# Token sums in larger sets, and z's silu ahead of the decay exponentials, in a one-core vision block

**Trace summary.** How to read it: one execution, slowest core, us unless ns; L and a number is a source line. 1 busy time by engine, 2 the same in 40 slices (tenths; PEclk the granted TensorE clock), 3 DMA queues, 4 the chain that set the end, 5 groups by cost and what they waited for, 6 DMA issues and landing times.

```text
span 129.1 us, 2481 instructions
## 1 busy us (share of the span) xinstructions
PE 117.5 (91%) x902; PEld 93.4 (72%) x902; DVE 67.2 (52%) x230; ACT 53.9 (42%) x135; POOL 39.9 (31%) x66
## 2 busy tenths in 40 slices
PE   5969999999989996998988999999999999999930
PEld 2324557887868764887865757999999999999930
DVE  1299980552998995677761767638333033111130
ACT  4144433802444998865223484002714522541300
POOL 7200000220395360002420006772656643433050
PEclk9999999999999999999999999999999999999998
DMA  3999999999999999992004000377651311200010
GB/s 43 393 405 395 331 341 273 280 327 315 307 306 296 299 312 289 289 290 84 0 0 127 0 0 19 99 103 153 146 98 28 57 26 31 45 9 0 4 34 20
DMA packets 13287, 21.23 MB, mean 164 GB/s; under 512 B 1752, under 2 KB 9290, under 8 KB 13274
## 3 DMA queue, kind: packets, MB, share of 16 engines
q1 hardware_dynamic: 11978, 18.95, 48.2%
q0 software_dynamic: 1152, 1.93, 8.1%
q10 hardware_dynamic: 144, 0.17, 0.8%
HBM read 19.51 MB, written 1.97 MB: 166 GB/s over the span
## 4 chain that ended last, share of the span: by engine, by line
PE 67%; DVE 12%; ACT 9%; DMA 4%; issue 2%; POOL 1%; SPq 1%; POOLq 0%; DVEq 0%
PE ps L1411 12%; PE ps L1146 9%; PE ps L1398 8%; PE ps L1381 6%; PE ps L1100 6%; PE ps L1402 5%; PE ps L1362 4%; DVE arena L835 4%; DMA arena<-wtok_dram 4%; PE ps L1370 2%; PE ps L1309 2%; PE ps L1357 1%; DVE arena L759 1%; DVE arena L896 1%; ACT arena L623 1%
## 5 line engine op out<-in xcount | busy, mean ns | idle before, releaser
L692 ACT ACTIVATE arena<-ps,b 128x128 f32<-128x128 f32 x48 | 13.3, 375 | 27.9 <-PE ps L1402 27.9
L449 POOL TENSOR_TENSOR rstd<-var,minus_half 128x2 f32<-128x2 f32 x8 | 5.5, 698 | 45.9 <-DVE var L781 24.1
L1411 PE MATMUL ps<-w,arena 128*128 128x192 f32 x96 | 17.0, 328 | 0.0
L1069 DVE SCALAR_TENSOR_TENSOR arena<-ps,arena 128x192 f32<-128x192 f32 x8 | 3.4, 419 | 25.2 <-PE ps L1411 21.3
L1411 PEld LDWEIGHTS ps<-w,arena 128*128 128x128 f32 x96 | 15.4, 190 | 0.2
L1146 PEld LDWEIGHTS ps<-arena 128*128 128x128 f32 (+1 forms) x64 | 10.2, 189 | 6.8 <-DVE arena L759 4.7
L1146 PE MATMUL ps<-arena 128*128 128x193 f32 (+1 forms) x64 | 13.5, 343 | 1.1 <-DVE arena L759 1.0
L759 DVE SCALAR_TENSOR_TENSOR arena<-arena,vec 128x192 f32<-128x192 f32 (+1 forms) x31 | 12.5, 418 | 1.6 <-ACT arena L562 0.7
L509 POOL DMA_INDIRECT out<-arena,tok_w x8 | 8.0, 1005 | 16.6 <-DVE arena L1069 16.6
L1398 PE MATMUL ps<-xr,w1a 128*128 128x128 f32 x96 | 12.0, 275 | 0.0
L494 POOL DMA_INDIRECT arena<-expert_rows,tok_u x8 | 7.9, 982 | 13.2 <-DVE tok_u L996 11.1
(11 more groups left out here) (184 smaller groups left out, 187.9 us busy)
## 6 DMA issues: line engine op xcount, KB each, us to landing
w<-w_dram SPq DMA_DIRECT2D x9, 576.0 KB, 13.0
w1a<-w1a_dram SPq DMA_DIRECT2D x9, 384.0 KB, 11.1
arena<-wtok_dram SPq DMA_DIRECT2D x7, 480.0 KB, 6.9
w1b<-w1b_dram SPq DMA_DIRECT2D x18, 96.0 KB, 11.1
arena<-xT_dram SPq DMA_DIRECT2D x6, 256.0 KB, 8.6
win<-win_dram SPq DMA_DIRECT2D x1, 676.5 KB, 12.2
token_base<-h SPq DMA_DIRECT2D x4, 96.5 KB, 3.0
expert_rows<-u SPq DMA_DIRECT2D x1, 384.0 KB, 2.6
```

The lines of the kernel that those rows point to most:

```text
L692: last = act.activation(hT[:, j % 2, f * P:(f + 1) * P], ps[:, l1_bank(j, f), l1_cols(f)], ACT.Gelu, bias=bias[:, f:f + 1])
L1411: last = mm(ps[:, 4 + j % 2, 0:D], hT[:, j % 2, f * P:(f + 1) * P], w2[:, expert(j), f], start=(f == 0), stop=(f == FC - 1))
```

**Old kernel.**

| what | before |
|---|---|
| median time (3 runs, 131.03 to 131.2) | 131.05 us |
| profiled execution: its own time, its span | 131.03 us, 129.1 us |
| TensorE busy | 117.5 us (91%) |
| VectorE busy | 67.2 us (52%) |
| ScalarE busy | 53.9 us (42%) |
| GpSimd busy | 39.9 us (31%) |
| chain that ended last | PE 67%, DVE 12%, ACT 9%, DMA 4% |
| mean granted clock of TensorE | 0.995 |

**Task.**

```python
tokens = patchify(shifted_concat(x), 16)                  # 512 tokens of 3840 values
h = layernorm(tokens, gamma, beta) @ W + b                # token stage, 512 x 192
# state-space block on u = layernorm(h)
z, xBC, dt = split(u @ W_in.T);  dt = softplus(dt + dt_bias)
x, B, C = split(silu(conv(xBC)))
L = exp(segsum(A * dt))                                   # decays, per head, 64 x 64
y = einsum(C, B, L, x * dt) + x * D_param
y = y * silu(z)                                           # the gating
h = h + (y * rsqrt(mean(y * y) + 1e-5) * norm_w) @ W_out.T
# mixture of 9 experts on layernorm(h): common expert 0 plus the routed one
h = h + moe(layernorm(h))
```

**Patch.** The beta sums run as sets of chunks 0; 1 and 2; 3 and 4; 5, 6 and 7. The squared-pixel and gamma sums of chunks 4 to 7 run together ahead of the last projection, squares first. In the state-space block ScalarE runs the three silu of z ahead of the four exponentials. The segment sums have four banks: 4, 0, then 3 once the C-B products have been masked, then 5 once the first silu of z has read it. The first half's outputs move to banks 6 and 7, which the other silu have read. A semaphore `cb_masked` takes the place of a generic one.

```diff
--- before.py
+++ after.py
@@ -35,8 +35,8 @@
 TAPS = 4
 XB = (1, 2, 1, 2)
 ZB = (5, 6, 7)
-SB = (4, 0, 4, 0)
-YB = ((3, 4), (1, 2))
+SB = (4, 0, 3, 5)
+YB = ((6, 7), (1, 2))
 OB = (0, 6, 3, 4)
 SUMS = (5, 7)
 TURN = (5, 7)
@@ -58,6 +58,7 @@
 
 
 WARM = 3
+BETAS = {0: (0,), 2: (1, 2), 4: (3, 4), KT - 1: (5, 6, 7)}
 TB = (1, 2, 5, 6)
 LN1 = ((1, 2), (5, 7))
 LAST = 96
@@ -282,6 +283,7 @@
         seg_ready = sem("seg_ready")
         decay_ready = sem("decay_ready")
         cb_ready = sem("cb_ready")
+        cb_masked = sem("cb_masked")
         x_turned = sem("x_turned")
         dcol_ready = sem("dcol_ready")
         skip_ready = sem("skip_ready")
@@ -644,10 +646,10 @@
                 act.wait_ge(seg_ready, i + 1)
                 act.activation(E[:, i], ps[:, SB[i], 0:DI], ACT.Exp).then_inc(decay_ready, 1)
 
+            for c in range(DC):
+                silu_z(c)
             for i in range(TILES):
                 decay(i)
-            for c in range(DC):
-                silu_z(c)
             def square_gated(half):
 
                 for c in range(DC):
@@ -861,8 +863,9 @@
 
             dve.wait_ge(cb_ready, 1)
             cumb = cum.unsqueeze(1).to_broadcast([P, TILES, SEQ])
-            link(dve.tensor_tensor(GTm[:], ps[:, 3, 0:TILES * SEQ].rearrange("p (t l) -> p t l", l=SEQ), cumb,
-                                   ALU.mult))
+            dve.tensor_tensor(GTm[:], ps[:, 3, 0:TILES * SEQ].rearrange("p (t l) -> p t l", l=SEQ), cumb,
+                              ALU.mult).then_inc(cb_masked, 1)
+            dve.wait_ge(cb_masked, 1)
 
             def mix(i):
 
@@ -1161,18 +1164,15 @@
             pe.wait_ge(seen_ready, 1)
             pe.wait_ge(sums_blanked, 1)
             for t in range(KT - 1):
-                beta_sums((t,))
+                if t in BETAS:
+                    beta_sums(BETAS[t])
                 project(t, (0, 1))
                 if t == QUADS:
                     gamma_sums(range(QUADS))
                     square_sums(range(QUADS), 0)
-                if t > QUADS:
-                    gamma_sums((t - 1,))
-                    square_sums((t - 1,), 0)
-            beta_sums((KT - 1,)).then_inc(beta_rows_ready, 1)
-            gamma_sums((KT - 2,))
-            square_sums((KT - 2, KT - 1), 0).then_inc(square_rows_ready, 1)
-            gamma_sums((KT - 1,)).then_inc(gamma_rows_ready, 1)
+            beta_sums(BETAS[KT - 1]).then_inc(beta_rows_ready, 1)
+            square_sums(range(QUADS, KT), 0).then_inc(square_rows_ready, 1)
+            gamma_sums(range(QUADS, KT)).then_inc(gamma_rows_ready, 1)
             project(KT - 1, (0, 1)).then_inc(projected, 1)
             token_squares(0)
             pe.wait_ge(gamma_rows_copied, 1)
@@ -1261,8 +1261,10 @@
             def segments(i):
 
                 pe.wait_ge(stairs_ready, i + 1)
-                if i >= 2:
-                    pe.wait_ge(decay_ready, i - 1)
+                if i == 2:
+                    pe.wait_ge(cb_masked, 1)
+                if i == 3:
+                    pe.wait_ge(zs_ready, 1)
                 mm(ps[:, SB[i], 0:DI], strict, segr[:, i], start=True, stop=True).then_inc(seg_ready, 1)
 
             def turn_x(i):
@@ -1329,11 +1331,10 @@
             turn_x(2)
             turn_x(3)
             pe.wait_ge(skip_ready, DC)
-            pe.wait_ge(decay_ready, 3)
+            pe.wait_ge(zs_ready, DC)
             skip_term(0)
             ssd(0)
             ssd(1)
-            pe.wait_ge(decay_ready, TILES)
             pe.wait_ge(xdt_ready, TILES)
             skip_term(1)
             ssd(2)
```

**Predicted.** The prediction took the kernel to be bound by chains of waits without slack in the token and segment stages. It summed 131.05 - 0.14 (token sums) - 0.38 (segment stage) to about 130.55 us, between 130.1 and 131.1.

**After the run.** Change in run time: -0.58%.

| | before | after |
|---|---|---|
| median | 131.05 us (131.03 to 131.2) | 130.27 us (130.03 to 130.69) |
| ratio, 95% interval | | 0.9942 (0.9913 to 0.997) |
| profiled execution: its own time, its span | 131.03, 129.1 us | 130.69, 128.6 us |

A forecast was written before the change was run, and what follows sets the result against it.

The forecast's parts named there:

- the token sums: Token stage: projecting chunk 6 as soon as its weights are there starts chunk 7's near 21.27 instead of 21.41, 0.14 us gained.
- the segment stage: State-space block up to the first gating: z's silu ahead of the exponentials lets gating start about 0.38 us earlier.
- postponed sums fill the tail: Token stage: sums put off until between the last two projections, 1,408 columns in 2.5 us, leave nearly no gain.
- The strongest way to the other side: Token stage: larger beta sets pack no better than single ones, tail grows 0.8 us, kernel 131.4 us; slower given 0.11.
- six operations "of about 0.53": Segment stage: VectorE's first mix, three more mixes and two products by dt, from near 52.5 to the gating at 55.7.
- The removed load is mostly paid back by the later first mix: Segment stage: the table load saved, 1.28 us, is mostly lost because VectorE's first mix waits from 50.93 until near 52.5.

**Why the prediction was right, and which term was mis-sized.**

The prediction was 130.55 us, in a range of 130.1 to 131.1, and faster as the likeliest outcome; 130.27 was measured. The direction and both places, the token sums and the segment stage, were right, and one term was too small. Some luck was in it: by the traces the two places gave 0.52 us in the forecast and 1.02 as found, and with either place changed alone the medians fell by 0.17 and 0.87, together 1.04. Taken from 131.05 that is about 130.0, just below the range; the time of 130.27 lies inside it because the runs of the changed kernel came out some 0.25 us slower than its parts add up to.

**The main cause.** The kernel is faster because z's silu no longer stands at the end of ScalarE's path to the first gating (VectorE's product of y and silu of z): counted from the last projection of the first half's tokens, the gating came 0.88 us sooner, after 33.80 us instead of 34.68. Before, that path was the convolution's silu, the load of Exp's table, four exponentials with gaps (2.71 us from 50.41 to 53.12), a second table load (1.30), z's silu (1.58), gating at 56.09. After, z's silu comes right behind the convolution's, whose table is loaded already; the exponentials follow one load, VectorE's first mix (its product of decays and masked C-B products) starts 0.53 us behind the start of the first of them (52.27 to 52.80), and the gating waits for VectorE's six operations from there on, 2.81 us. Of the exponentials' 2.71 all but 0.53, that is 2.18, and a load (1.30) left the path, 2.81 took their place, and smaller differences around z's silu, 0.21 together, make up the rest of 0.88. With the token sums of before put back, the kernel took 130.16 us against 131.03; with the new order but only two banks for the segment sums, and TensorE's other work put ahead of the third and fourth, 130.06. With the token sums alone changed, the gating took 34.68 us as before.

**Token sums: 0.14 predicted, 0.14 found.** The prediction sized a set of sums by its fullest column group, 0.17 us plus 1.67 ns a column, fitted on two figures of before (832 columns in 1.56 us, 384 in 0.81). The new tail, the sums between the last two projections, of 1,408 columns took 2.47 us where that gives 2.52, and a set of 768 held TensorE for 1.38 (10.88 to 12.26) where it gives 1.45. That postponed sums fill the tail was right: by part 5 of the two pages the same 80 products kept TensorE busy for 7.8 us instead of 9.1, but while VectorE still makes weights TensorE now stands idle longer, 0.95, 0.23 and 0.18 us ahead of three projections, against 0.22 once before. The exact agreement is in part luck: with the late start of 0.54 taken off, chunk 6's projection ended 0.05 us later than forecast, and the tail was 0.05 shorter. The token part alone took 130.86 us against 131.03, ratio 0.999 (0.9979 to 1.0001): not told from nothing by the time, but the four traces with the larger sets give 14.11 or 14.12 us to the last projection, the three without 14.25 or 14.26.

**The strongest way to the other side did not come.** It held that larger sets would pack no better than single ones, which would add 0.8 us to the tail and bring 131.4; the tail came within 0.05 of what was reckoned.

**Segment stage: 0.38 predicted, 0.88 found.** The mis-sized term is VectorE's run from the first mix to the gating: six operations "of about 0.53", 3.2 us. They took 2.81. The duration of one, 0.55, is not the distance at which they start, 0.47; a row of before already showed two mixes in 1.02 us (54.35, L871), that is 0.55 + 0.47. This is 0.39 of the 0.50 that were missing. The rest, 0.11, lies in z's silu: it started 0.54 us after the start of the convolution's last silu (48.87 to 49.41), where the prediction put it at the place of the old table load, 0.65 after it.

**"The removed load is mostly paid back by the later first mix"** was right in mechanism and too strong in size. Counted from the last projection the first mix came 1.47 us later (29.52 us before, 30.99 after), and VectorE stood idle for 1.56 us ahead of it; but before, it had waited behind its first mix too, 1.45 us for TensorE's turns of x, and from that mix to the gating it was 5.16 us. With two of its products by dt moved into that wait, the gating came 0.72 us sooner still and the kernel took 129.49 us against 131.0.

**What the added banks did.** Nothing beyond the order, once silu came first: with two banks for the segment sums and TensorE's other work put ahead, ScalarE's gaps of 0.71 and 0.15 us returned, and VectorE, busy with its own run, never met them. In the old order one more bank brought the gating 0.64 us sooner by itself (130.37 us against 131.03), since there the gaps lay on the path. The theory that only the order could gain was therefore wrong; two remedies for one path don't add up.

**Table sets.** Between 49 and 56 us the trace shows two table loads before and one after. A third, at 60.73 before, is gone too, since Exp's table is still there when it is wanted next; it wasn't on the chain that ended last. The Trainium skill ("ScalarE: Activation LUTs", section "Table sets: the hidden batching unit") says that tables are loaded as sets and that grouping calls of one set saves loads; the traces agree, with seven loads in all before and five after.

**The 0.78 and the 1.02.** Stage by stage the traces give 0.14 + 0.88 = 1.02 us, while the medians differ by 0.78. The profiled execution of after got its second chunk of weights 0.54 us later than that of before; with that taken off, its 130.69 us would be 130.15. The other runs of after took 130.03 to 130.41 us; what each of them met wasn't traced, so the cause of the difference between the medians and the stages stays open.

**What to carry to other kernels.**

Size a run of independent operations on one engine by the distance of their starts, not by the duration of one. When an operation is moved off the end of a path, look for what sets the end next, here another engine's queue behind a later first input; fill the wait that this opens. And compare traces stage by stage from an event that both share, since a late first transfer can hide half a microsecond of gain.

**What the runs showed of the hardware.**

- ScalarE began to scale the second chunk's weights at 6.97 to 7.69 us over the seven traces, by the same transfers in the same order. The kernel's time moves with it: after the change and with the new order on two banks the scaling started 0.72 us apart (7.69 and 6.97) and the times lay 0.77 apart (130.69 and 129.92), while from trace to trace the time from the gating to the end agrees to within 0.1 us.
- A change of ScalarE's table cost its 1.28 us and next to nothing more: after the change silu ended at 50.96, the load ran from 50.98 to 52.26, and the exponential started at 52.27. The Trainium skill ("ScalarE: Activation LUTs", section "What ACT_TABLE_LOAD costs") gives about 1.28 us for the load, with which the trace agrees, and another 1.38 for a drain, which this trace doesn't show; the measurement decides.
- Operations of VectorE on 128x384 that don't feed one another start 0.47 us apart at a duration of 0.55. Four of them took 1.96 us, which is three distances and one duration.
